# Fused decoder layers on one core: fp16 halves for the keys and queries of the first cross attention, and some of its maxima copied by ScalarE

### What is the reference?

```python
def _L0_xattn_ref(x, y, Wq, bq, Wk, bk, Wv, bv, Wo, bo):
    # x (1, 1024, 128), y (1, 6404, 96), 8 heads of 16
    q = x @ Wq + bq
    k = y @ Wk + bk
    v = y @ Wv + bv
    ...
    weight = jnp.einsum('bhqd,bhkd->bhqk', q, k) * scale     # scale = 1/4
    weight = jax.nn.softmax(weight, axis=-1)
    out = jnp.einsum('bhqk,bhkd->bhqd', weight, v)
    out = out.transpose(0, 2, 1, 3).reshape(B, SQ, D_EMBED)
    return out @ Wo + bo
```

### What does the change do?

Keys and queries are kept as two fp16 parts in place of three bf16 ones, both scaled by 16 (the scale of the product, 1,024 with the 1/4 in it, is taken out again in the exponential and where the maxima are made). The three part products fit into the 64 rows of one pass, so a head's scores take one matmul in place of two, and the splits, the loads and the on-chip arrays of keys and queries shrink with it. In units 1 to 3 a pair whose number is 2 or 3 modulo 8, and which comes second in its tile, becomes a "spare" pair: ScalarE copies its two banks to bf16 between the two exponentials of the next tile, the next entry of the ring waits for that copy, and VectorE merges the copy into a running maximum; once a unit that running maximum is reduced.

```diff
-Q_PARTS = (0, 0, 0, 1, 1, 2)
-K_PARTS = (0, 1, 2, 0, 1, 0)
-ROWS0 = 16 * len(Q_PARTS)
...
-K_ROWS = ((0, 0), (16, 0), (32, 1), (48, 2), (64, 0), (80, 0), (96, 1))
-M_ROW0 = 112
+K_ROWS = ((0, 0), (16, 1), (32, 0))
+M_ROW0 = 48
+K_SCALE0, Q_SCALE0 = 16.0, 16.0
+S_SCALE0 = 4 * K_SCALE0 * Q_SCALE0
...
-QS_ROWS = ((0, 0), (16, 1), (32, 0), (48, 0), (64, 2), (96, 1))
-LOW_ROWS = 64
+QS_ROWS = ((0, 0), (16, 0), (32, 1))
...
-                            finish(G.tensor_tensor(kr[:], kf[:], part(0), ALU.subtract), split)
-                            finish(G.tensor_tensor(part(1), kr[:], zeros[:, 0:P], ALU.add), split)
-                            finish(G.tensor_tensor(kf[:], kr[:], part(1), ALU.subtract), split)
-                            finish(G.tensor_tensor(part(2), kf[:], zeros[:, 0:P], ALU.add), k0_split)
+                            finish(G.tensor_tensor(part(1), kf[:], part(0), ALU.subtract), k0_split)
...
-                            ACTIVATE(kf[:], psV[:, 0:P], ACT.Identity, bias=bk0[:])
-                            ACTIVATE(k0_parts[s][:, 0, P * j:P * j + P], psV[:, 0:P], ACT.Identity, bias=bk0[:])\
+                            ACTIVATE(kf[:], psV[:, 0:P], ACT.Identity, bias=bk0[:], scale=K_SCALE0)
+                            ACTIVATE(k0_parts[s][:, 0, P * j:P * j + P], psV[:, 0:P], ACT.Identity, bias=bk0[:],
+                                     scale=K_SCALE0)\
...
-                    ACTIVATE(qf[:, cols], B[j + 2][:], ACT.Identity, bias=bq4[:], scale=0.25)
-                    ACTIVATE(q_parts[:, 0, cols], B[j + 2][:], ACT.Identity, bias=bq4[:], scale=0.25).then_inc(s_qf, 1)
+                    ACTIVATE(qf[:, cols], B[j + 2][:], ACT.Identity, bias=bq_scaled[:], scale=Q_SCALE0)
+                    ACTIVATE(q_parts[:, 0, cols], B[j + 2][:], ACT.Identity, bias=bq_scaled[:], scale=Q_SCALE0).then_inc(s_qf, 1)
...
-                    step(V.tensor_tensor(qr[:, cols], qf[:, cols], q_parts[:, 0, cols], ALU.subtract))
-                    step(V.tensor_copy(q_parts[:, 1, cols], qr[:, cols]))
-                    step(V.tensor_tensor(qf[:, cols], qr[:, cols], q_parts[:, 1, cols], ALU.subtract))
-                    V.tensor_copy(q_parts[:, 2, cols], qf[:, cols]).then_inc(q_split, 1)
+                    V.tensor_tensor(q_parts[:, 1, cols], qf[:, cols], q_parts[:, 0, cols], ALU.subtract).then_inc(q_split, 1)
...
-        ks = sb("keys", [P, H0 // 2, 2, KVP], BF16)
+        ks = sb("keys", [P, H0 // 2, KVP], FP16)
...
         lead_max = sb("lead_max", [P, 8, 2, CHUNK0], BF16)
         maxima = sb("maxima", [P, 4, 4, CHUNKS0 + 1])
+        spare = copied[:, 2:4, :, :]
+        spare_max = sb("spare_max", [P, 2, 2, CHUNK0], BF16)
...
-        mpart = sb("mpart", [P, 3, 16], BF16)
+        mpart = sb("mpart", [P, 3, 16], FP16)
...
-        psM = [ps(f"M{i}", [P, 512]) for i in range(3)]
+        psM_ring = ps("M", [P, 3, 512])
+        psM = [psM_ring[:, i, :] for i in range(3)]
...
+        in_tile, spare_number, spare_pair = {}, {}, []
+        SPARE_AT, SPARE_PAIRS = 1, (2, 3)
         entry, pair = EARLY + LEAD - COPIED_LEAD + 1, PAIRS + LEAD
...
                     if kind == "max" and pair == UNITS * PAIRS:
                         continue
+                    if kind == "max" and pair % 8 in SPARE_PAIRS and len(in_tile.get((u, t), ())) == SPARE_AT:
+                        kind = "spare"
+                        spare_number[entry] = len(spare_number)
+                        spare_pair.append(pair)
                     in_tile.setdefault((u, t), []).append((kind, entry, pair // PAIRS, pair % PAIRS))
-                    entry, pair = entry + 1, pair + (kind == "max")
+                    entry, pair = entry + 1, pair + (kind in ("max", "spare"))
...
+        taken_before = [2 * (e - sum(s < e for s in spare_number)) for e in range(LAST_ENTRY + 3)]
...
+        def spare_banks(entry):
+
+            first = 2 * entry % 3
+            return [psM_ring[:, 2:3, :], psM_ring[:, 0:1, :]] if first == 2 else [psM_ring[:, first:first + 2, :]]
...
             def _(e):
                 nc.gpsimd.memset(maxima[:], LOWEST).then_inc(consts, 1)
                 e.wait_ge(consts, 1)
+                e.wait_ge(k.q_rest, 32)
+                nc.gpsimd.memset(spare_max[:], LOWEST).then_inc(spare_cleared, 1)
                 for u in range(UNITS):
+                    if u < UNITS - 2:
+                        e.wait_ge(spare_taken, u + 1)
+                        nc.gpsimd.memset(spare_max[:], LOWEST).then_inc(spare_cleared, 1)
                     if u == UNITS - 1:
                         e.wait_ge(to_pow, 1)
...
-                                         ACT.Exp).then_inc(exped, 1)
+                                         ACT.Exp, scale=1.0 / S_SCALE0).then_inc(exped, 1)
+
+                def copy_spare(entry):
+                    n = spare_number[entry]
+                    e.wait_ge(spare_mm, 2 * n + 2)
+                    if n >= 2:
+                        e.wait_ge(spare_merged, n - 1)
+                    out = spare[:, n % 2, :, :]
+                    banks = spare_banks(entry)
+                    heads = 2 // len(banks)
+                    for b, scores in enumerate(banks):
+                        ins = nc.scalar.activation(out[:, b:b + heads, :], scores[:, :, 0:CHUNK0], ACT.Copy)
+                    ins.then_inc(spare_copied, 1)
...
+                        before = in_tile.get((u, t - 1) if t else (u - 1, TILES0 - 1), ())
                         weights(u, t, 0)
+                        for kind, entry, _, _ in before[SPARE_AT:SPARE_AT + 1]:
+                            if kind == "spare":
+                                copy_spare(entry)
                         if u and t == 0:
                             copy_output(u - 1)
                         weights(u, t, 1)
...
-                        T.matmul(banks[j], qs[r, u, 0, h, P * qt:P * qt + P], key_chunk(2 * (u // 2) + h, c)[r, :],
+                        T.matmul(banks[j], qs[r, u, h, P * qt:P * qt + P], key_chunk(2 * (u // 2) + h, c)[r, :],
                                  start=True, stop=True).then_inc(done, 1)
...
                 def free_banks(entry):
 
-                    e.wait_ge(max_done, max(2 * entry - 1, 0))
+                    for before in (entry - 2, entry - 1):
+                        if before in spare_number:
+                            e.wait_ge(spare_copied, spare_number[before] + 1)
+                    e.wait_ge(max_done, max(taken_before[entry] - ((entry - 1) not in spare_number), 0))
                     return psM[2 * entry % 3], psM[(2 * entry + 1) % 3]
...
+                def next_spare(u, pair, entry):
+                    maximum(u, pair, [bank[:, 0:CHUNK0] for bank in free_banks(entry)], spare_mm)
...
                 def scores(u, t, g):
                     n = TILES0 * u + t
                     if n:
                         e.wait_ge(exped, 2 * n + g - 1)
-                    for low in range(2):
-                        for j in range(2):
-                            r = slice(64 * j, 64 * j + 64)
-                            ins = T.matmul(psE[:, 2 * g + j, :], key_tile(2 * (u // 2) + g, low, t)[r, :], qs[r, u, low, g, :],
-                                           start=(low == 0), stop=(low == 1))
-                            if low:
-                                ins.then_inc(scored, 1)
+                    for j in range(2):
+                        r = slice(64 * j, 64 * j + 64)
+                        T.matmul(psE[:, 2 * g + j, :], key_tile(2 * (u // 2) + g, t)[r, :], qs[r, u, g, :],
+                                 start=True, stop=True).then_inc(scored, 1)
...
+                        e.wait_ge(max_done, taken_before[entry] + 2)
+                        give_maxima(u, entry)
...
+                def merge_spare(n):
+                    e.wait_ge(spare_copied, n + 1)
+                    e.wait_ge(spare_cleared, spare_pair[n] // PAIRS)
+                    if n:
+                        e.wait_ge(spare_merged, n)
+                    mine = spare_max[:, spare_pair[n] % 8 - SPARE_PAIRS[0], :, :]
+                    V.tensor_tensor(mine, mine, spare[:, n % 2, :, :], ALU.max).then_inc(spare_merged, 1)
+
+                def merge_spares_until(entry):
+                    while spares_left and spares_left[0] < entry:
+                        merge_spare(spare_number[spares_left.pop(0)])
...
+                def take_spares(u, entry):
+                    merge_spares_until(entry)
+                    e.wait_ge(spare_merged, spares_through(u))
+                    V.tensor_reduce(maxima[:, 0:4:2, 2:4, CHUNKS0].rearrange("p j q -> p q j"), spare_max[:], AX.X, ALU.max)\
+                        .then_inc(spare_taken, 1)
+                    e.wait_ge(spare_taken, u)
...
+                def give_maxima(u, entry):
                     if u == 0:
                         end_running()
-                    columns = maxima[:, :, :, 0:CHUNKS0 + (u == 0)]
```

(93 more changed lines are left out.)

15 lines of the change are left out of this document (5 added, 10 removed).

### What did one profiled run look like?

How to read it: one execution, slowest core, us unless ns; L and a number is a source line. 1 busy time by engine, 2 the same in 40 slices (tenths; PEclk the granted TensorE clock), 3 DMA queues, 4 the chain that set the end, 5 groups by cost and what they waited for, 6 DMA issues and landing times. The chain is left out here.

```text
span 2594.2 us, 37475 instructions
## 1 busy us (share of the span) xinstructions
PE 2304.3 (89%) x13054; PEld 858.1 (33%) x13054; DVE 1987.8 (77%) x2868; ACT 1618.2 (62%) x2006; POOL 301.8 (12%) x334
## 2 busy tenths in 40 slices
PE   6888867999999979899887589999999999996897
PEld 3555511222222213344333223333333333332343
DVE  5677789999998125444698689999999999966876
ACT  5555477777777874443422678888888888753211
POOL 5666600000000000000055100000000000000000
PEclk8899956999999998999889679999999999998999
DMA  4454470221100119976111111112112111111100
GB/s 137 135 163 144 142 129 19 67 67 41 28 25 25 31 35 219 217 192 175 38 65 56 56 57 50 31 49 69 32 33 84 33 32 32 33 37 65 54 1 8
DMA packets 196241, 188.49 MB, mean 73 GB/s; under 512 B 18948, under 2 KB 155945, under 8 KB 195645
## 3 DMA queue, kind: packets, MB, share of 16 engines
q1 hardware_dynamic: 195780, 186.03, 26.3%
q10 hardware_dynamic: 288, 0.20, 0.0%
HBM read 144.60 MB, written 41.48 MB: 72 GB/s over the span
## 5 line engine op out<-in xcount | busy, mean ns | idle before, releaser
L2512 ACT ACTIVATE y_probs<-y_E,y_mask_bias 128x1024 f32<-128x1024 f32 x408 | 450.2, 1111 | 143.9 <-PE y_E L2607 142.2
L2824 DVE TENSOR_TENSOR y_acc<-y_acc,y_probs 128x1024 f32<-128x1024 f32 x400 | 487.2, 1218 | 41.3 <-ACT y_probs L2512 24.5
L1221 ACT ACTIVATE x_probs<-x_E 128x1024 f32<-128x1024 f32 x408 | 395.2, 1022 | 127.4 <-PE x_E L1282 126.7
L1406 DVE TENSOR_REDUCE x_maxima<-x_M 128x1 f32<-128x496 f32 x660 | 401.2, 670 | 21.0 <-PE x_M L1262 14.9
L2615 PE MATMUL y_O<-y_probs,y_values 128*64 128x512 f32 x1632 | 395.4, 604 | 0.0
L2603 PE MATMUL y_E<-y_q_parts,y_keys 64*128 64x512 f16 x2448 | 333.4, 378 | 1.5 <-ACT y_copied L2487 1.3
L2487 ACT ACTIVATE y_copied<-y_M 128x1024 bf16<-128x1024 f32 (+1 forms) x246 | 243.4, 989 | 30.2 <-PE y_M L2567 30.1
L1296 PE MATMUL x_O<-x_probs,x_values 128*32 128x512 f32 x1632 | 218.2, 607 | 0.4 <-ACT x_probs L1221 0.4
L1929 DVE TENSOR_TENSOR f_hidden<-f_act_out,f_spread 128x512 f32<-128x512 f32 x160 | 110.6, 692 | 130.9 <-ACT f_act_out L1733 80.6
L1282 PE MATMUL x_E<-qs,x_keys 64*128 64x512 bf16 x1376 | 182.3, 377 | 4.9 <-ACT x_probs L1221 2.7
L1733 ACT ACTIVATE f_act_out<-f_b 128x512 f32<-128x512 f32 x160 | 95.4, 597 | 137.4 <-PE f_b L1799 132.8
(11 more groups left out here) (503 smaller groups left out, 2999.9 us busy)
## 6 DMA issues: line engine op xcount, KB each, us to landing
f_spread<-comb_dram SPq DMA_DIRECT2D x160, 256.0 KB, 4.7
y_values<-v_dram SPq DMA_DIRECT2D x208, 128.0 KB, 2.2
v_dram<-a_v_out SPq DMA_DIRECT2D x26, 512.0 KB, 2.6
k_dram<-a_k_parts SPq DMA_DIRECT2D x26, 512.0 KB, 3.3
x_values<-v_dram SPq DMA_DIRECT2D x100, 128.0 KB, 2.2
y_keys<-k_dram SPq DMA_DIRECT2D x36, 256.0 KB, 2.9
ssm_c_rows<-c_dram SPq DMA_DIRECT2D x16, 512.0 KB, 3.6
v_dram<-a_v_out SPq DMA_DIRECT2D x26, 256.0 KB, 2.1
```

Source lines behind the costliest of these rows:

```text
L1221: nc.scalar.activation(probs[:, n % 2, 2 * g:2 * g + 2, :], psE[:, 2 * g:2 * g + 2, :], ACT.Exp).then_inc(exped, 1)
L1406: V.tensor_reduce(maxima[:, 2 * j + h, qt, c:c + 1], psM[(2 * entry + j) % 3][:, 0:CHUNK0], AX.X, ALU.max).then_inc(max_done, 1)
L2512: A(probs[:, i, :], psE[:, 2 * (i % 2):2 * (i % 2) + 2, :].rearrange("p a b -> p (a b)"), ACT.Exp, bias=mask_bias[:, c * TILES_IN_TURN + i ...
L2824: ins = V.tensor_tensor(acc[:, u % 2, :], acc[:, u % 2, :], probs[:, i, :], ALU.add)
```

### How fast was the old version?

| what | value |
|---|---|
| time, median of 3 | 2596.43 us (2587.91 to 2599.7) |
| the profiled execution's own time | 2595.96 us |
| its span | 2594.2 us |
| TensorE busy | 2304.3 us (89%) |
| VectorE busy | 1987.8 us (77%) |
| ScalarE busy | 1618.2 us (62%) |
| GpSimd busy | 301.8 us (12%) |
| first cross attention, by the timeline | from 340.7 us to past 950 us |
| mean granted clock | 0.935 |

### What was predicted before the run?

VectorE was taken to set the pace in units 0 to 2, TensorE close behind, and ScalarE nearly in unit 3. The terms 5 + 1 + 8 + 15 - 4 - 4 made 21 us faster: 2575 us, range 2545 to 2606.

### Faster or slower?

Slower: a run takes 0.59% more time than it did.

The changed kernel took 2612.07 us (median of 10 runs, 2600.16 to 2617.76) beside 2596.84 us (median of 10) for the kernel before: ratio 1.0059, 95% interval 1.0043 to 1.0075, that is some 15 us slower. The forecast was 2575 us. In the ten runs of the changed kernel the three with a granted clock of 0.934 to 0.936 took 2600 to 2608 us, the seven at 0.929 to 0.931 took 2611 to 2618; the profiled one, 2608.06 us, is of the first kind, so its stages add up to 12 us and not to 15.

What follows compares the result with a forecast made beforehand.

Steps and rivals of the forecast that it cites:

- The start, a shorter split and fewer loads, 5 us and 1 us: Start: query split falls from 4.6 us to about 1.7, three of six loads go: 5 us, plus 1 us in opening stage.
- Unit 3, where ScalarE alone would set the pace, 8 us: Unit 3: scores halve to 0.55 us a tile, ScalarE alone is left, 2.25 us a tile falls to about 2.09: 8 us.
- Units 0 to 2, 15 us from a lighter TensorE closing VectorE's 6% of idle time: Units 0 to 2: TensorE 0.55 us a tile lighter, most of VectorE's 6% idle time (25 us) can close: 15 us gained.
- A spare pair, 0.1 us of loss each, 4 us: Some 37 pairs trade two reductions (1.33 us) for one merge (0.62), but the ring waits for ScalarE's copy: 4 us lost.
- The ends of units, 9 us of which 4 count: Running maximum's reduction and small new steps add about 3 us in each of three units, part hides: 4 us lost.
- The way that the prediction named to the other side: Copies delay second exponentials, VectorE waits 37 us, new steps cost 9: about 2628 us; slower by over 0.5% given 0.13.

### Why was the prediction wrong?

**The main cause of the outcome: the spare pairs cost VectorE more time than the reductions that they took off it.** With the spare pairs taken out of the changed kernel and the fp16 halves kept, it took 2577.26 us, 0.9944 of the kernel before; with them it took 1.0059 of it. In units 0 to 2, where the maxima of the next unit are made, 32.9 us were lost. The work at the ends of units is 10 of them: with that work left out these units took 435.9 us in place of 446.1. The 33 spare pairs are 21 to 23, 0.6 to 0.7 us each: with them left out too the units took 415.1 us, and with 17 fewer 434.2. These are times of one profiled execution each, good to 1 or 2 us; by whole times halving the number gave back only 5 us.

**The mechanism.** In this loop TensorE feeds VectorE from three PSUM banks, in program order: a pair of maxima, scores, a second pair, then the values, 1.06 us of fp32 matmuls. A plain tile is 2.46 us, four reductions of 0.615 us back to back, and by the timeline the second pair is what keeps VectorE at work while TensorE does the values. The spare pair, whose maxima ScalarE copies out for a later merge, was that second pair. With it given to ScalarE, VectorE had nothing, waited 1.39 us, and then did the 0.67 us merge when reductions were waiting again: 1.39 + 0.67 against the 1.23 us saved is 0.8 us of loss as a bound; in one spare pair's two tiles the timeline shows 0.62 us over two plain ones. The Trainium skill's page TensorE: Matmul & The Clock Gate says, in "Architectural detail: the array is 16× 32×32, not 1× 128×128", that TensorE's queue can pull weight loads ahead of matmuls in flight. The trace agrees: at 645.48 us the scores' weight loads start while the pair's matmuls (645.47, 0.38 us) are under way. The matmuls themselves came in the program's order, the next pair's 1.50 us after the spare one, behind the values.

Point by point:

- **The start, a shorter split and fewer loads, 5 us and 1 us.** It held: the queries' split fell from 4.6 us to 1.7 us, six loads (3.54 us) became three (1.57 us), and the last of them was done 5.6 us earlier. The first exponential came 5.5 us earlier; over seven executions with this start it came 3.1 to 9.5 us earlier, so the nearness of the number is partly luck.
- **Unit 3, where ScalarE alone would set the pace, 8 us.** It held: 112.9 us became 103.3, 9.6 us. With each score matmul issued twice it was 112.9 again. The forecast's 2.25 us a tile came from 820 to 900 us, which takes in the end of unit 2; unit 3 alone went from 2.21 to 2.03 us a tile.
- **Units 0 to 2, 15 us from a lighter TensorE closing VectorE's 6% of idle time.** This step failed. From 425 to 875 us VectorE's idle time ahead of the maxima is 21.0 us before and 22.2 us with the halves alone, and issuing each score matmul twice moved those units by 1 us (414.1 against 415.1). The 6% were few and fixed waits: in the kernel before only 11 waits of VectorE for a matmul of the maxima, 13.4 us together, lie between 432 and 844 us, and in all other tiles its reductions run back to back. A share of idle time over a window was taken for slack in each tile; the tile's own timeline shows that there was none.
- **A spare pair, 0.1 us of loss each, 4 us.** The sign was right, the size was wrong by six or seven times: 0.6 to 0.7 us each, 21 to 23 us. The two reductions that it saves are 1.23 us back to back and not 1.33, the merge is 0.67 and not 0.62, and there were 33 such pairs and not 37. The prediction compared the ring's pace with and without the copy and laid the wait on ScalarE's 1 us. The copy was not it: without any copy units 0 to 2 fell by 6.1 us only, and VectorE still waited 1.20 us. What was left out is the 1.06 us of values between the spare pair and the next, and that the merge doesn't fall into the wait. With the merge alone moved into that wait, units 0 to 2 fell by 13.3 us and the whole kernel by 9.7.
- **The ends of units, 9 us of which 4 count.** Mis-sized: 10.2 us count. Hardly any of it hides, as VectorE is the limit there, and two parts were not foreseen. One step of VectorE, a 128x16 multiplication, took 1.21 us in place of 0.17 while GpSimd cleared the running maximum. And after 5.38 us without a reduction, of which TensorE was idle for 5.29, the granted clock was down (0.66 over 10 us) and eight value matmuls took 1.94 us in place of 1.06. How much of the fall is the long pause's is open: in the kernel without spare pairs the clock was down (0.83 over 10 us) at two unit ends though TensorE had paused for 1.7 and 1.8 us only, while with the unit-end work alone left out it kept 1.00 through pauses of 1.9 and 2.0 us.

The way that the prediction named to the other side comes nearest in size: idle time that doesn't close, a wait of 1 us for each spare pair, and the new steps at 9 us. Its cause was not the one that showed, as it laid the wait on ScalarE's copy holding back the second exponential. With the measured sizes and its own terms for start and unit 3, 6 + 8 - 23 - 10 = 19 us slower; 15 were measured.

### What carries over to other kernels?

When work is moved off the engine that sets the pace, look at what it does in the time that comes free: here it stood idle, since the moved piece was what filled its wait for the next data, and the piece that came back in exchange (the merge) arrived when it was busy. Putting the exchanged work into the gap itself gave back 13 of the 33 us lost in these units. Moving a piece whose neighbour in the feeder's order follows at once, here the first pair of a tile, is the other way to try; no run here shows what it gives. And read slack from the timeline of one steady tile: four back-to-back reductions in 2.46 us, with no idle time between, say more than 94% busy over 280 us.

### What did the runs show of the hardware?

- A GpSimd instruction can slow one on VectorE. The clearing of 128x1984 bf16 (1.75 us) stretched a 128x16 fp32 multiplication by a constant from 0.17 to 1.21 us, at both unit ends where it ran (1.20 us at the other); at the third, and with the clearing left out, the same step took 0.17 us. The Trainium skill's page GPSIMD Engine Reference says in "Key points" that GpSimd shares its SBUF interfaces with VectorE and contends with instructions that use a two-port mode or two SBUF inputs. The trace agrees in so far as the small reduction, with one input, was not slowed (0.39 us with the clearing and without) and the multiplication was; no run here shows which mode the multiplication ran in.
- Reducing bf16 from SBUF is hardly faster a value than reducing fp32 from PSUM: 1984 values took 2.22 us, 1.12 ns each, and 496 took 0.615 us back to back, 1.24 ns each. The bf16 maximum of 992 pairs took 0.67 us, a fp32 subtraction of 512 pairs in the queries' split 0.69. The Trainium skill's page VectorE: DVE Perf Modes says the same in "The perf-mode tier table (the rule you actually need)", where a reduction has one rate for every type and a two-input operation runs twice as fast in bf16 from SBUF as in fp32.
